# Cross-attention: a subtraction of row minima on VectorE instead of GpSimd

### Which function is being tuned?

```python
qh = split_heads(q @ Wq.T + bq)
kh = split_heads(k @ Wk.T + bk)
vh = split_heads(v @ Wv.T + bv)
scores = einsum('bhqd,bhkd->bhqk', qh, kh) / sqrt(32)
scores = where(mask == 0, -1e9, scores)
e = exp(scores - max(scores)) * mask
probs = e / (sum(e) + 1e-09)
attn = einsum('bhqk,bhkd->bhqd', probs, vh)
x = attn @ Wo.T + bo + q
out = (x - mean(x)) / sqrt(var(x) + 1e-05) * ln_g + ln_b
```

### What does the change do?

The subtraction SB(b) moves from GpSimd's list to VectorE's. On GpSimd it stood behind the first normalization of the block, NM(g, 0, 0). On VectorE it stands behind AL(d - 1, 1), which makes the second half of the low part of the attention output, and ahead of `values(d)` and of TO(d, 0, 0). Operands, shape (128x1232, float32, both inputs in SBUF) and the semaphore that it raises are the same.

```diff
+            def SB(b):
+                if not has(b):
+                    return
+                dve.wait_ge(min_ready, 2 * b + 2)
+                e = E_rows[b % 2][:, 2:4, HQ:QH, 0:SK]
+                tt(e, e, rowmin[:, b % 2, 1, 2:4, :].unsqueeze(3).broadcast_to((P, 2, HQ, SK)), ALU.subtract) \
+                    .then_inc(shifted, 1)
...
-                RC(d, 0, 0), MX(d, 1), AL(d - 1, 1)
+                RC(d, 0, 0), MX(d, 1), AL(d - 1, 1), SB(d)
                 if d > 0:
                     values(d)
                 TO(d, 0, 0), RS(d - 1, 0), SS(d - 1, 0), RC(d, 0, 1), TI(d + 1, 0, 0), TI(d + 1, 0, 1), SM(d)
...
-            def SB(b):
-                if not has(b):
-                    return
-                pool.wait_ge(min_ready, 2 * b + 2)
-                e = E_rows[b % 2][:, 2:4, HQ:QH, 0:SK]
-                tt(e, e, rowmin[:, b % 2, 1, 2:4, :].unsqueeze(3).broadcast_to((P, 2, HQ, SK)), ALU.subtract) \
-                    .then_inc(shifted, 1)
...
-                LN(g - 2, 0), RD(g - 2, 1), LN(g - 2, 1), LN(g - 2, 2), NM(g, 0, 0), SB(g), LN(g - 2, 3), XL(g + 2, 0)
+                LN(g - 2, 0), RD(g - 2, 1), LN(g - 2, 1), LN(g - 2, 2), NM(g, 0, 0), LN(g - 2, 3), XL(g + 2, 0)
```

### Where does the old version spend its time?

One profiled execution on the slowest core, in us unless ns is written; L12 is line 12 of the kernel. 1 busy time (PEld: TensorE's weight loads), 2 busy tenths in 40 slices (PEclk: granted clock), 3 DMA queues, 4 the chain that ended last, 5 costly groups with the idle time before them and its releaser, 6 DMA issues.

```text
span 609.9 us, 16815 instructions
## 1 busy us (share of the span) xinstructions
PE 560.1 (92%) x6528; PEld 378.3 (62%) x6528; DVE 458.3 (75%) x630; ACT 447.2 (73%) x1883; POOL 460.7 (76%) x409
## 2 busy tenths in 40 slices
PE   5794899989999999999999999999999999995891
PEld 4571576666766666666767666666666676763660
DVE  3355576949769796969787888889696969788841
ACT  3339387657867979797988979797979797978721
POOL 0305743948949897989979797989897988958877
PEclk9987799989999999999999999999999999996987
DMA  9914400212314141413224141414141412121211
GB/s 309 358 54 156 122 3 18 70 37 74 137 37 139 52 140 53 154 56 101 109 67 143 36 156 53 140 69 142 42 152 53 141 69 88 54 87 53 87 71 69
DMA packets 32788, 60.27 MB, mean 99 GB/s; under 512 B 3522, under 2 KB 4290, under 8 KB 32708
## 3 DMA queue, kind: packets, MB, share of 16 engines
q1 hardware_dynamic: 32708, 59.20, 28.8%
HBM read 42.41 MB, written 16.78 MB: 97 GB/s over the span
## 4 chain that ended last, share of the span: by engine, by line
PE 81%; ACT 8%; DVE 7%; POOL 1%; issue 1%; DMA 0%; POOLq 0%; SPq 0%; DVEq 0%
PE proj L427 29%; PE proj L290 23%; PE ring L400 6%; PE ring L377 6%; ACT E L476 6%; PE proj L424 4%; PE ring L406 3%; PE ring L363 3%; PE proj L300 2%; PE ring L372 2%; PE proj L317 2%; DVE E L554 1%; DVE rowmin L560 1%; ACT QT L468 1%; DVE AT_lo L599 1%
## 5 line engine op out<-in xcount | busy, mean ns | idle before, releaser
L476 ACT ACTIVATE E<-E,rowmin 128x77 f32<-128x77 f32 x768 | 263.8, 350 | 18.7 <-DVE rowmin L560 18.7
L699 POOL TENSOR_TENSOR E<-E,inv_sum 128x1232 f32<-128x1232 f32 x64 | 145.1, 2277 | 36.0 <-DVE inv_sum L575 36.0
L476 ACT ACTIVATION_READ_ACCUMULATOR E<-E,rowmin 128x1 f32 x768 | 146.3, 191 | 0.0
L737 POOL TENSOR_TENSOR Y<-Y,g_row 128x512 f32<-128x512 f32 x64 | 82.8, 1294 | 49.5 <-ACT Y L503 49.5
L692 POOL TENSOR_TENSOR xT_lo<-xT_in,xT_hi 128x512 fp32r<-128x512 f32 x60 | 76.1, 1290 | 44.8 <-ACT xT_hi L458 44.8
L554 DVE STREAM_TRANSPOSE E<-ring 128x1024 f32<-128x1024 f32 (+1 forms) x96 | 95.9, 1037 | 9.6 <-PE ring L377 6.2
L513 ACT ACTIVATE AT_hi<-ring 128x512 fp32r<-128x512 f32 x64 | 34.6, 594 | 80.9 <-PE ring L406 80.9
L560 DVE TENSOR_REDUCE rowmin<-E 128x32 f32<-128x2496 f32 x32 | 86.8, 2712 | 0.0
L739 POOL TENSOR_TENSOR Y<-Y,b_row 128x512 f32<-128x512 f32 x64 | 82.5, 1289 | 5.0
L587 DVE STREAM_TRANSPOSE PT_main<-E 128x1024 f32<-128x1024 f32 x64 | 78.2, 1223 | 1.2 <-POOL E L699 0.9
L608 DVE TENSOR_TENSOR Y<-proj,Y 128x512 f32<-128x512 f32 x64 | 43.4, 678 | 42.5 <-PE proj L427 42.5
(11 more groups left out here) (69 smaller groups left out, 818.7 us busy)
## 6 DMA issues: line engine op xcount, KB each, us to landing
xT_in<-in_xT SPq DMA_DIRECT2D x64, 256.0 KB, 2.8
Y<-in_x SPq DMA_DIRECT2D x64, 256.0 KB, 4.2
out_y<-Y SPq DMA_DIRECT2D x64, 256.0 KB, 2.0
PT_main<-in_maskT SPq DMA_DIRECT2D x4, 768.0 KB, 9.1
Y<-in_WqT SPq DMA_DIRECT2D x4, 256.0 KB, 5.0
WkT_in<-in_WkT SPq DMA_DIRECT2D x1, 1024.0 KB, 8.6
WvT_in<-in_WvT SPq DMA_DIRECT2D x1, 1024.0 KB, 10.4
Y<-in_WoT SPq DMA_DIRECT2D x1, 1024.0 KB, 11.4
```

Source lines behind the costliest of these rows:

```text
L476: last = cp(e, e, ACT.Exp, scale=-1.0, bias=rowmin[:, b % 2, h, r, i:i + 1], accum_out=rowsum[:, b % 2, h, r, i:i + 1])
L699: tt(e, e, inv_sum[:, b % 2, h, 2 * p:2 * p + 2, :].unsqueeze(3).broadcast_to((P, 2, HQ, SK)), ALU.mult).then_inc(probs_ready, 1)
L737: tt(Y[:, i, :], Y[:, i, :], g_row[:, :], ALU.mult).then_inc(scaled, 1)
```

### What were the times without the change?

| | |
|---|---|
| time, median of 3 runs | 611.68 us (610.68 to 611.72) |
| the profiled execution's own time | 611.69 us |
| its span in the profile | 609.9 us |
| TensorE busy | 560.1 us, 92% |
| VectorE busy | 458.3 us, 75% |
| GpSimd busy | 460.7 us, 76% |
| ScalarE busy | 447.2 us, 73% |
| TensorE busy between 300 and 333 us | 33.00 of 33.00 us |
| chain that ended last | TensorE 81%, ScalarE 8%, VectorE 7%, GpSimd 1% |

### What did the forecast say?

TensorE was taken to set the time in the middle blocks, with losses only where blocks 1, 2 and 3 delay its query matmuls: 1.43 + 0.63 + 0.61 = 2.7 us, giving 614.4 us, range 612.4 to 616.6.

### Faster or slower?

Change in run time: +0.56%.

| | before | after |
|---|---|---|
| time, median | 611.61 us (610.68 to 613.30, 8 runs) | 614.62 us (613.52 to 617.17, 8 runs) |
| the profiled execution's own time | 611.69 us | 613.52 us |
| its span | 609.9 us | 611.3 us |
| TensorE / VectorE busy | 560.1 / 458.3 us | 558.4 / 478.5 us |
| ScalarE / GpSimd busy | 447.2 / 460.7 us | 447.3 / 424.6 us |

The ratio after to before is 1.0056, 95% interval 1.0041 to 1.0071: slower by 2.5 to 4.3 us of 611.6. GpSimd does 36 us less and VectorE 20 us more, but what counts is three places. In the rows, AT_lo is the low part of the attention output, V_tail at L657 the multiplication that ends the value bias, `proj L290` the query matmuls that wait for it, and `Y<-proj,Y` the residual.

What follows compares the result with a forecast made beforehand.

Steps and rivals of the forecast that it cites:

- three terms: Delay before query matmuls: full 1.43 us in block 1; 0.63 and 0.61 us left in blocks 2 and 3 after gains.
- The length of VectorE's instruction: Moved subtraction on VectorE: about 1.43 us per block, estimated from its sum over the same 128x1232 elements.
- The rival: VectorE subtracts at twice the assumed speed, 0.7 us: 0.5 us loss, 612.2 us; chances faster 0.04, within 0.2% 0.16.
- V_tail's wait for GpSimd: Value bias, blocks 2 and 3: V_tail seems to wait for GpSimd's subtraction; moving it returns 0.80 and 0.82 us.
- What the other blocks absorb: Middle blocks: VectorE's 1.48 us idle before the output projection's first wait absorbs the subtraction; start and drain about nothing.
- TensorE's granted clock: Blocks 1 to 3: a longer gap could lower TensorE's clock, costing some 1.5 us more; not in the sum.

### Why was the prediction right, and what it left out?

**The main cause.** The kernel is slower because, in blocks 1 to 3, VectorE's subtraction, which adds 1.35 us, stands ahead of the value bias that TensorE's query matmuls wait for. TensorE's idle time there grew from 5.7 to 8.1 us, and the stretch of the program that holds these three blocks from 99.67 to 102.10 us. With the subtraction moved in these three blocks alone the kernel took 615.70 us and that stretch 102.12 us; with it moved in the other 13 alone, 611.64 us and 99.63 us. The same instruction on the same engine, only behind the value bias, gave 609.05 us, less than the 611.69 us of the kernel before. So neither the engine nor its load is the cause, but the place in VectorE's list.

**The forecast of a loss of 2.7 us, to 614.4 us,** held: 614.62 us was measured, 3.0 us over before by the medians, 2.43 us in the traces of the stretch that matters. The forecast's three terms, 1.43, 0.63 and 0.61 us for blocks 1, 2 and 3, came out as 1.35, 0.56 and 0.54 us. That the total lies within 0.3 us of the forecast is in part luck, since the stretch of the three blocks accounts for only 2.43 of the 3.0 us.

**The length of VectorE's instruction** had been taken from its sum over as many elements, 1.43 us. It took 1.43 us as a rule and added 1.35 us to the chain, as it starts a little before the instruction ahead of it ends (in block 1 at 90.57 against 90.66 us). The rival, an instruction of half that length, did not come true.

**V_tail's wait for GpSimd.** The forecast said that V_tail's multiplication, the last instruction of the value bias, takes 1.1 us in blocks 2 and 3 because it waits for GpSimd's subtraction, and that moving the subtraction gives back 0.8 us in each. It does: with the subtraction on VectorE it takes 0.28 us, and with GpSimd's subtraction cut to 0.30 us too, at 608.45 us for the kernel. That block 3 is like block 2 had only been assumed; there, before, GpSimd's subtraction ran to 166.67 + 2.27 = 168.94 us and V_tail ended at 169.09. The net loss of 0.56 and 0.54 us is 0.07 us under the forecast in each block, about what the subtraction added less than its length.

**What the other blocks absorb.** In the blocks that repeat, VectorE's 1.48 us of idle time ahead of the residual were to take up the subtraction. They did in blocks 4 to 14: that wait, 1.47 to 1.50 us before, is gone, and the residual starts 4.25 us after the low part of the attention output in both kernels. In block 15, in the drain, VectorE had idled only 0.49 us there, and still the rest took no longer: from behind block 3 to the end, every kernel took 418.3 to 418.5 us, with the subtraction on either engine. So the 36 us that GpSimd was freed of bought nothing there; what the move off GpSimd did gain is that V_tail no longer met the subtraction in blocks 2 and 3.

**The step that missed: TensorE's granted clock.** The forecast named it only as a risk of 1.5 us more when a wait gets longer, with no term in the sum. The longer waits added no slow group in the trace: the group of 12 query matmuls behind the wait of block 2 took 4.57 us before, at a granted clock of 0.75 to 0.82 in the 8 us around it, and 3.03 us after, while that of block 3 went from 3.03 to 4.54 us. So the traces hold one such group each, and the term is about zero between them. But shortening the waits to 1.23 us in blocks 2 and 3 took the slow group away, and gave 1.5 us on top of the 1.6 us of waiting, both with the subtraction behind the value bias and with GpSimd's cut short. A clock term that the forecast put on the side of the loss lay in the kernel before as well.

**What stays open.** The medians differ by 3.0 us, the traces by 2.43 in the three blocks. Single executions of after at a mean granted clock of 0.954 to 0.957 took 616.45 to 617.17 us, those at 0.960 took 613.52 to 614.65. The kernel before is split alike: at 0.962 its 25 executions took 610.37 to 611.77 us, at 0.957 to 0.960 612.20 to 613.37. More slow groups would explain that, but those executions left no trace of their stages, so it is not shown. Nor is it shown what makes the start vary: up to the end of the low part in block 1 it took 90.4 to 92.8 us over the kernels, and 90.66 and 92.80 us in two that do the same work up to there.

### What carries over to other kernels?

When an instruction moves to another engine, read that engine's list behind its new place: what stands right behind it is delayed by about its whole length (here 1.35 of 1.43 us), and a block that differs from the rest (here three of 16) can hold the whole loss. Where something on the chain stands there, put the moved instruction behind it: the same move cost 3.0 us ahead of the value bias and gained 2.6 us behind it. An engine with 1.5 us of idle time before a wait could take an instruction that adds 1.35 us for nothing; the 36 us taken off GpSimd gained time only where one of its instructions had held up VectorE's.

### What did the runs show of the hardware?

In these traces a VectorE instruction with both inputs in SBUF did not end before a GpSimd instruction on SBUF that had begun ahead of it. In block 2 before, V_tail's 0.28 us multiplication took 1.1 us, to the end of GpSimd's subtraction at 129.84 us, while the two instructions ahead of it, with one input in PSUM, kept 0.28 and 0.41 us (timeline of VectorE):

```profile
128.37 0.28 DVE L645 TENSOR_TENSOR V_tail<-proj,bv_rows 128x128 f32<-128x128 f32 x1
128.57 0.41 DVE L646 TENSOR_TENSOR V_main<-proj,bv_rows 128x256 f32<-128x256 f32 x1
128.90 1.08 DVE L649 TENSOR_TENSOR V_tail<-V_tail,const_sb 128x128 f32<-128x128 f32 x1
```

The moved subtraction met this itself once, in the drain of the kernel after (timelines of GpSimd and VectorE):

```profile
562.88 2.28 POOL L707 TENSOR_TENSOR E<-E,inv_sum 128x1232 f32<-128x1232 f32 x1
```

```profile
564.79 1.68 DVE L569 TENSOR_TENSOR E<-E,rowmin 128x1232 f32<-128x1232 f32 x1
```

It took 1.68 instead of 1.43 us: GpSimd's instruction ended at 562.88 + 2.28 = 565.16 us, 0.37 us after it began. From 40 us on, the six traces hold seven such overlaps, and each was longer: four multiplications of V_tail at 1.08 to 1.09 us, three subtractions at 1.66 to 1.68 us. Without an overlap they took 0.28 and 1.43 to 1.45 us. The Trainium skill, page "SBUF — State Buffer", section "Who interferes with whom", says that a VectorE instruction with two SBUF inputs contends with a GpSimd instruction that reads SBUF, that the pair of ports they share is an exclusive lock, and that the order of issue decides which of the two is blocked. The trace agrees, for the order in which GpSimd's is first, the only one in these seven overlaps: V_tail ended 0.14 us after GpSimd's subtraction did in block 2 before, 129.98 against 129.84 us.

Equal waits of TensorE did not cost the same. Before, it idled 2.03 us ahead of the query matmuls of block 2 and 2.04 us ahead of those of block 3, and only the first group ran partly at the lower of the two clock levels, 1.2 instead of 2.4 GHz (4.57 against 3.03 us). The granted clock of before around the first group (start:end, length, TensorE busy and instructions, granted clock, DMA share, GB/s):

```profile
128.00:132.00 4.00, 1.97 (x10) 0.82 0.00 0
132.00:136.00 4.00, 4.00 (x15) 0.75 0.00 0
```

After, with 2.58 us in both, only the second did (4.54 us). Both patterns came again, one in each: with the subtraction moved in blocks 1 to 3 alone, 2.58 us in both and the second group slow (4.55 us); with it moved in the other blocks alone, 2.02 and 2.03 us and the first slow (4.58 us). With 1.22 to 1.23 us in both blocks neither group was slow, and neither was that of block 1 after the longest wait of all, 2.96 us after the change (3.03 us). The length of the wait alone doesn't decide it.
